# Attention and routed experts on one core: token pieces in two buffers, other heads for the steps of the next batch, and another order of the exponentials

**Profiler page.** The page is one execution under the profiler, slowest core; times in us unless marked ns, Lnnn a source line. Parts: engine busy times, 40 slices in busy tenths (PEclk is TensorE's granted clock), DMA queues, the critical chain, the costliest instruction groups (busy, mean ns, idle before and its releaser), DMA issues. The chain is left out here.

```text
span 1066.1 us, 23693 instructions
## 1 busy us (share of the span) xinstructions
PE 919.6 (86%) x6288; PEld 838.9 (79%) x6288; DVE 690.9 (65%) x1846; ACT 668.2 (63%) x1699; POOL 691.6 (65%) x1045
## 2 busy tenths in 40 slices
PE   4889898988898979797979797979798986999986
PEld 4788887878787878686868686868687875898985
DVE  5656566767675757666767666666757564867675
ACT  5767676766665666666666666666767664154643
POOL 3866475757576666667575747585848575577676
PEclk9999999999998999999999899999999997999998
DMA  6567565434342434333323333333333344889693
GB/s 189 117 146 174 128 141 130 108 56 105 58 99 48 96 65 96 65 84 71 85 67 86 75 79 82 78 82 68 85 72 82 59 88 123 254 269 320 185 296 120
DMA packets 255653, 123.38 MB, mean 116 GB/s; under 512 B 213740, under 2 KB 235487, under 8 KB 255584
## 3 DMA queue, kind: packets, MB, share of 16 engines
q1 hardware_dynamic: 244864, 101.18, 40.8%
q0 software_dynamic: 8064, 21.25, 5.4%
q10 hardware_dynamic: 2656, 0.14, 0.2%
HBM read 39.87 MB, written 33.63 MB: 69 GB/s over the span
## 5 line engine op out<-in xcount | busy, mean ns | idle before, releaser
L495 POOL TENSOR_TENSOR pn<-prob,rinv 128x333 f32<-128x333 f32 x256 | 185.5, 749 | 261.3 <-DVE rinv L1058 260.7
L502 POOL TENSOR_TENSOR pl<-pn,ph 128x333 f16<-128x333 f32 x256 | 202.2, 812 | 0.0
L651 ACT ACTIVATE ph<-prob,rinv 128x333 f16<-128x333 f32 x256 | 133.0, 568 | 30.2 <-DVE rinv L1058 27.4
L856 DVE SCALAR_TENSOR_TENSOR v_lo<-ps_g,vscale,v_hi 128x512 f16<-128x512 f32 (+1 forms) x96 | 71.9, 749 | 119.8 <-ACT v_hi L643 119.6
L657 ACT ACTIVATE prob<-ps_s,nmax 128x333 f32<-128x333 f32 x128 | 69.0, 539 | 108.3 <-DVE nmax L862 108.2
L1221 PE MATMUL ps_k<-ln_hi,w_hi 128*128 128x334 f32 x256 | 88.0, 344 | 41.6 <-POOL ln_lo L444 38.6
L842 DVE SCALAR_TENSOR_TENSOR k_lo<-ps_k,vecs,k_hi 128x334 fp32r<-128x334 f32 x128 | 72.2, 564 | 65.2 <-ACT k_hi L628 63.7
L1221 PE MATMUL ps_ar<-pth,v_hi 128*128 128x256 f16 (+1 forms) x384 | 106.9, 278 | 1.2 <-DVE o_lo L1022 1.2
L628 ACT ACTIVATE k_hi<-ps_k,vecs 128x334 fp32r<-128x334 f32 x128 | 69.2, 541 | 58.8 <-PE ps_k L1221 58.1
L1221 PE MATMUL ps_ar<-pth,v_lo 128*128 128x256 f16 (+1 forms) x384 | 105.1, 274 | 0.0
L1221 PE MATMUL ps_ar<-ptl,v_hi 128*128 128x256 f16 (+1 forms) x384 | 104.9, 273 | 0.0
(11 more groups left out here) (387 smaller groups left out, 3234.2 us busy)
## 6 DMA issues: line engine op xcount, KB each, us to landing
xin<-by_first SPq DMA_DIRECT2D x32, 130.0 KB, 3.3
xin<-by_second SPq DMA_DIRECT2D x14, 260.0 KB, 4.0
x_all<-in_x_dram SPq DMA_DIRECT2D x7, 512.0 KB, 3.9
rows_turned<-x2t_hi SPq DMA_DIRECT2D x13, 256.0 KB, 2.4
rows_turned<-x2t_lo SPq DMA_DIRECT2D x13, 256.0 KB, 2.4
w_hi<-rows_turned SPq DMA_DIRECT2D x13, 256.0 KB, 3.1
w_lo<-rows_turned SPq DMA_DIRECT2D x13, 256.0 KB, 3.6
x_all<-by_first SPq DMA_DIRECT2D x12, 260.0 KB
```

The lines of the kernel that those rows point to most:

```text
L495: pool.tensor_tensor(pn[:, i, 0:KEYS], prob[:, h % 2, i, 0:KEYS], rinv[:, h % 2, i:i + 1].to_broadcast([P, KEYS]), ALU.mult).then_inc(norm ...
L502: pool.tensor_tensor(pl[:, h % 2, i, 0:KEYS], pn[:, i, 0:KEYS], ph[:, h % 2, i, 0:KEYS], ALU.subtract).then_inc(pl_ready, 1)
L651: act.activation(ph[:, par, i, 0:KEYS], prob[:, par, i, 0:KEYS], ACT.Identity, scale=rinv[:, par, i:i + 1]).then_inc(ph_ready, 1)
L856: dve.scalar_tensor_tensor(out=v_lo[0:rows, half, j, :], in0=ps_v[0:rows, :], scalar=vscale[0:rows, 0:1], in1=v_hi[0:rows, half, j, :], op ...
```

**Timings so far.**

| | us |
|---|---|
| median of 3 runs | 1068.31 (1066.63 to 1073.54) |
| profiled execution | 1067.82 |
| its span, first to last instruction | 1066.1 |
| mean granted clock of TensorE in it | 0.957 |
| PE busy in the span | 919.6 |

**Computes.**

```python
# per batch: cross attention with 8 heads of 128, keys and values from media and tokens
xn, ln = layernorm(ctx, gamma_media, beta_media), layernorm(layernorm(x), gamma_lat, beta_lat)
q = (ln @ Wq + bq) * 128 ** -0.5
k, v = split(concat(xn, ln) @ Wkv + bkv)
out = softmax(q @ k.T) @ v            # per head
x = x + tanh(g_xattn) * (out @ Wo + bo)
# then a gated layer with 8 experts, of which 2 are chosen per token, and a shared one
h = layernorm(x)
x = x + tanh(g_ffn) * (routed_experts(h) + shared_expert(h))
```

**Patch.**

- `ln_hi` and `ln_lo` get a second buffer; batch b uses buffer b mod 2 (argument `q` of the step functions). ln_hi of a batch waits for the readers of the batch two before it.
- The steps of the token chain of batch b+1 move to other heads of b (`LATER`; `FIRST` in batch 0): reciprocal deviations in h0, z in h1 and h2, the transposes in h3 and h4, ln_hi and ln_lo in h5, the next media rows are loaded in h3. Statistics of batch b+2 are taken in h6 and aggregated in h7.
- Value groups 0 and 1 of b+1 are made in h6 and h7, groups 2 to 5 in h0, h2, h3 and h5 (batches 0 and 1 differ: `VG_FIRST`). h1 and h4 have none. Group 0 waits for ln_lo of its batch.
- The bank of `ps_ar` that held the sums (`rsum`, `rraw`) becomes `ps_x`. The routing matmuls and transposes and the token transposes write it; the sums lie behind the scores in `ps_s[0]`. The waits on the exponentials in `turn2`, `route2` and `count2`, and those of the scores on the routing, go; waits among the users of `ps_x` come.
- ACT does both exponentials ahead of k_hi and q_hi; DVE does the reciprocal ahead of the low part of k.
- SP loads the rest of x in batch 0 two pieces a step instead of one.
- The loop covers two batches a turn, five turns.

```diff
-VG_AT = {7: 0, 0: 1, 1: 2, 2: 3, 3: 4, 4: 5}
+FIRST = dict(recip=1, z0=2, z12=3, turn0=4, turn1=5, hi=6, lo=6, media=4)
+LATER = dict(recip=0, z0=1, z12=2, turn0=3, turn1=4, hi=5, lo=5, media=3)
+VG_FIRST = {0: 1, 1: 2, 2: 3, 3: 4, 5: 5}
+VG_LATER = {0: 2, 2: 3, 3: 4, 5: 5}
...
+def _when(b):
...
+    return FIRST if isinstance(b, int) and b == 0 else LATER
...
+def _value_group(b, h):
...
+    early = isinstance(b, int)
+    if h >= 6:
+        g = h - 7 if early and b == 0 else h - 6
+        return (b + 1, g) if g >= 0 and _live(b + 1, BATCH) else None
+    at = VG_FIRST if early and b < 2 else VG_LATER
+    return (b, at[h]) if h in at and _live(b, BATCH) else None
...
+        rsum, rraw = ps_s[0][:, KPAD:KPAD + TT], ps_s[0][:, KPAD + TT:KPAD + 2 * TT]
...
-        ps_av = ps_ar[:, 0, :]
-        rsum = ps_ar[:, 1, 0:2 * TT].rearrange("p (q i) -> p q i", q=2)
-        rraw = ps_ar[:, 1, 2 * TT:4 * TT].rearrange("p (q i) -> p q i", q=2)
+        ps_av, ps_x = ps_ar[:, 0, :], ps_ar[:, 1, :]
...
                         keep_turned(b)
-                    if h == 5 and _live(b + 2, BATCH):
+                    if b == 0 and 2 * h < REST:
+                        for n in range(2 * h, min(2 * h + 2, REST)):
+                            rest_of_x(n)
+                    if h == _when(b)["media"] and _live(b + 2, BATCH):
                         next_media(b)
-                    if b == 0 and h < REST:
-                        rest_of_x(h)
                     if b == 1:
...
-                if h == 2 and _live(b + 1, BATCH):
+                if h == _when(b)["recip"] and _live(b + 1, BATCH):
...
-                if h == 6 and _live(b + 1, BATCH):
-                    tokens_lo(b + 1)
+                if h == _when(b)["lo"] and _live(b + 1, BATCH):
+                    tokens_lo(b + 1, 1 - q)
...
-            def tokens_hi(b):
+            def tokens_hi(b, q):
...
-                _wait(act, qk_projected, 2 * HEADS * b)
-                _wait(act, v_projected, VGROUPS * b)
-                act.activation(ln_hi[:, :, :], lnf[:, :, :], ACT.Copy).then_inc(lnhi_ready, 1)
+                _wait(act, qk_projected, 2 * HEADS * (b - 1))
+                _wait(act, v_projected, VGROUPS * (b - 1))
+                act.activation(ln_hi[:, q, :, :], lnf[:, :, :], ACT.Copy).then_inc(lnhi_ready, 1)
...
                 if _live(s, STEPS):
-                    if h == 6 and _live(b + 1, BATCH):
-                        turned_tokens(b + 1, 1)
                     exponentials(s, h, 0)
+                    exponentials(s, h, 1)
                 if _live(s + 1, STEPS):
                     k_part(s + 1, (h + 1) % 2, (h + 1) % HEADS)
-                if _live(s, STEPS):
-                    exponentials(s, h, 1)
-                if _live(s + 1, STEPS):
                     q_part(s + 1, (h + 1) % 2, (h + 1) % HEADS)
...
                     copy_info(b)
-                if h == 6 and _live(b + 1, BATCH):
-                    tokens_hi(b + 1)
+                if h == _when(b)["hi"] and _live(b + 1, BATCH):
+                    tokens_hi(b + 1, 1 - q)
                 if _live(s, STEPS):
...
                     turned2(b)
-                bv = b + 1 if h == 7 else b
-                if h in VG_AT and _live(bv, BATCH):
-                    v_piece(bv, VG_AT[h])
-                if h == 5 and _live(b + 1, BATCH):
-                    turned_tokens(b + 1, 0)
+                if _value_group(b, h):
+                    v_piece(*_value_group(b, h))
+                for c in range(FC):
+                    if h == _when(b)["turn%d" % c] and _live(b + 1, BATCH):
+                        turned_tokens(b + 1, c)
                 if h == 6 and _live(b - 1, ROUTED):
...
                     exponentials2(b)
-                if h == 3 and _live(b + 1, BATCH):
+                if h == _when(b)["z0"] and _live(b + 1, BATCH):
                     normalise(b + 1, 0)
-                if h == 4 and _live(b + 1, BATCH):
+                if h == _when(b)["z12"] and _live(b + 1, BATCH):
                     normalise(b + 1, 1)
...
                     ranks(b)
+                if _live(s, STEPS):
+                    if h == 1 and isinstance(b, int) and b == 0:
+                        dve.wait_ge(bn_ready, 7)
+                        dve.wait_ge(rstd_ready, 1)
+                    if h == 7 and _live(b + 2, BATCH):
+                        dve.wait_ge(bn_ready, 3 * b + 10)
+                        dve.wait_ge(rstd_ready, b + 2)
+                    dve.wait_ge(exp_ready, 2 * s + 2)
+                    _wait(dve, pl_ready, TT * (s - 1))
+                    dve.reciprocal(rraw, rsum).then_inc(rinv_ready, 1)
+                    dve.wait_ge(rinv_ready, 2 * s + 1)
+                    dve.tensor_scalar(rinv[:, h % 2, :], rraw, LIFT, None, ALU.mult).then_inc(rinv_ready, 1)
+                    if h == 1 and isinstance(b, int) and b == 0:
+                        aggregate(b + 1)
+                    if h == 7 and _live(b + 2, BATCH):
+                        aggregate(b + 2)
                 if _live(s + 1, STEPS):
                     k_part(s + 1, (h + 1) % 2, (h + 1) % HEADS)
-                if _live(s, STEPS):
-                    if h == 1 and _live(b + 1, BATCH):
-                        dve.wait_ge(bn_ready, 3 * b + 7)
-                        dve.wait_ge(rstd_ready, b + 1)
-                    dve.wait_ge(exp_ready, 2 * s + 2)
-                    _wait(dve, pl_ready, TT * (s - 1))
-                    dve.reciprocal(rraw[:, h % 2, :], rsum[:, h % 2, :]).then_inc(rinv_ready, 1)
-                    dve.wait_ge(rinv_ready, 2 * s + 1)
-                    dve.tensor_scalar(rinv[:, h % 2, :], rraw[:, h % 2, :], LIFT, None, ALU.mult).then_inc(rinv_ready, 1)
-                    if h == 1 and _live(b + 1, BATCH):
-                        aggregate(b + 1)
-                if _live(s + 1, STEPS):
                     q_part(s + 1, (h + 1) % 2, (h + 1) % HEADS)
...
                     selected(b)
-                if h == 6 and _live(b + 1, BATCH):
-                    tokens_lo(b + 1)
+                if h == _when(b)["lo"] and _live(b + 1, BATCH):
+                    tokens_lo(b + 1, 1 - q)
                 if h == 7 and _live(b - 1, ROUTED):
                     turned2_lo(b)
-                bv = b + 1 if h == 7 else b
-                if h in VG_AT and _live(bv, BATCH):
-                    v_piece(bv, VG_AT[h])
+                if _value_group(b, h):
+                    v_piece(*_value_group(b, h))
                 if h == 0 and second:
...
                     better_group(b)
-                if h == 0 and _live(b + 1, BATCH):
+                if h == 0 and isinstance(b, int) and b == 0:
                     statistics(b + 1)
+                if h == 6 and _live(b + 2, BATCH):
+                    statistics(b + 2)
                 if h == 2 and first:
...
-            def turn_tokens(b, c, bank=ps_v):
+            def turn_tokens(b, c, bank=ps_x):
...
-                if c == 0:
-                    _wait(pe, vlo_ready, VGROUPS * b)
-                elif bank is ps_v:
-                    pe.wait_ge(tok_scaled, 2 * FC * b + 2)
+                if c == 0 and _live(b - 4, ROUTED):
+                    pe.wait_ge(ordered, ORDERED * (b - 4) + 6)
+                elif c == 0 and _live(b - 3, ROUTED):
+                    pe.wait_ge(logits2, b - 2)
+                elif bank is ps_x:
+                    pe.wait_ge(tok_scaled, 2 * FC * b + 2 * c)
...
-                product(ps_qa[:, 0:TOK], [(wq(w_hi, c, h), wq(w_lo, c, h), ln_hi[:, c, 0:TOK], ln_lo[:, c, 0:TOK])
+                product(ps_qa[:, 0:TOK], [(wq(w_hi, c, h), wq(w_lo, c, h), ln_hi[:, q, c, 0:TOK], ln_lo[:, q, c, 0:TOK])
                                           for c in range(FC)]).then_inc(qk_projected, 1)
...
-            def project_v(b, g):
+            def project_v(b, g, q):
                 half, j = divmod(g, 3)
                 if g == 0:
-                    pe.wait_ge(tok_scaled, 2 * FC * (b + 1))
+                    pe.wait_ge(lnlo_ready, FC * (b + 1))
+                if isinstance(b, int) and b == 0 and g == 0:
+                    pe.wait_ge(tok_scaled, 2 * FC)
                 else:
...
                 j0, j1 = (j * P, (j + 1) * P) if j < 2 else (TOK, KEYS)
-                product(ps_v[0:j1 - j0, :], [(ln_hi[:, c, j0:j1], ln_lo[:, c, j0:j1], wv(w_hi, c, half), wv(w_lo, c, half))
+                product(ps_v[0:j1 - j0, :], [(ln_hi[:, q, c, j0:j1], ln_lo[:, q, c, j0:j1], wv(w_hi, c, half), wv(w_lo, c, half))
...
-            def turn2(b, s):
+            def turn2(b):
...
                 pe.wait_ge(z2_ready, TT * b)
-                pe.wait_ge(exp_ready, 2 * s + 2)
                 for c in range(FC):
...
-            def count2(b, s):
+            def count2(b):
...
                     pe.wait_ge(consts, 7)
+                if _live(b - 2, ROUTED):
+                    pe.wait_ge(logits2, b - 1)
                 pe.wait_ge(paired, PAIRED * (b - 3) + 2)
```

(70 more changed lines are left out.)

76 lines of the change are left out of this document (37 added, 39 removed).

**Outcome.** New time over old: 0.9517, so faster.

The changed kernel takes 1018.36 us (median of 4 runs, 1014.95 to 1019.27) against 1068.65 for the kernel before, also over 4 runs: ratio 0.9517, 95% interval 0.9478 to 0.9557. The profiled execution has a span of 1015.8 us.

The account below looks back on a forecast made before the run. TensorE work was taken as the floor, its waits as the prize. Batches of 52.4 us instead of 55.15 save 33 over twelve, plus 7.5 and 2.1 at the ends: 42.6 off, 1025 us; 8-in-10 range 1004 to 1054.

Parts of the forecast that it names:

- pn of h3 after the start of h3: Start of GpSimd's run: 4.36 us before the change, taken as 4.0 after it, ends 3.8 and 4.4.
- GpSimd's run with ln_lo: GpSimd from pn of h3 through the row copy, 19.15 us without waiting for anybody, then ln_lo itself, 0.88.
- group 0 after the start of h3: Value group 0 in h6 waits for GpSimd's ln_lo and can start 24.15 us after h3 starts.
- idle ahead of group 0: In h6 TensorE arrives 18.9 us after the start of h3 and idles 5.25 us until ln_lo is done.
- price of the half clock: After the idle in h6 TensorE runs at half clock, costing 2.3 us, ends 1.5 and 3.1.
- h7, h0, h1, h2 together: Routing matmuls in their own bank and moved value groups make these four steps 22.95 us, 7.0 shorter.
- batches 0 to 2: GpSimd has no sends there, so its run is shorter: 1, 3 and 3.5 us gained.
- the order of the exponentials: Both exponentials ahead of k_hi and q_hi, reciprocal ahead of k_lo: cost zero, ends -0.4 and +0.6 per short step.
- the loop's edge: Loop body doubled to two batches: an edge costs at most 0.1 us in h0, with half as many edges.
- hold each other up: Rival, 12%: GpSimd's pn and pl hold VectorE's pick in h4, delaying rinv of h5; 1069 us, no change.
- The low clock: Rival, 3%: TensorE stays at half clock from group 0 to the end of h7; 1107 us, slower.
- PE becomes the only bound: Rival, 8%: GpSimd's run doesn't gate group 0, so a batch is TensorE's 44.8 us of work; 932 us.

Follow-up runs that it names:

- the kernel with the copies in h5: Changed kernel plus two GpSimd row copies that nothing reads, in h5 of batches 2 to 14, inside GpSimd's run from pn of h3 to ln_lo: 1052.7 us.
- the kernel with the waits back: Changed kernel with TensorE's waits on the exponentials put back ahead of token turns, routing and counting: 1040.3 us.
- 944.4: Changed kernel with ln_lo wholly on VectorE and GpSimd's deviations and routing-group mask moved from h5 to h4: 944.4 us, ratio 0.8840.
- the kernel with the old groups: Changed kernel with only the value groups put back to their former heads (group 0 in h7, 1 to 5 in h0 to h4): 991.4 us.

**Why the prediction was right, point by point.**

**The sum.** 1025 was forecast, 1018.4 measured. Step by step (measured values are means over batches 3 to 14):

| term of the prediction | forecast | measured |
|---|---|---|
| pn of h3 after the start of h3 | 4.0 | 3.78 |
| GpSimd's run with ln_lo | 20.03 | 20.25 |
| group 0 after the start of h3 | 24.15 | 24.16 |
| idle ahead of group 0 | 5.25 | 4.93 |
| price of the half clock | 2.3 | 2.1 |
| h7 after h3 | 29.45 | 29.27 |
| h7, h0, h1, h2 together | 22.95 | 22.87 |
| batch | 52.4 | 52.13 |
| batches 0 to 2 | 7.5 | 11.9 |

The price of the clock is read from the stretch from group 0 to h7: batch 9 takes 518.60 - 514.19 = 4.41 instead of 3.0, a price of 1.4; the mean is 5.11, a price of 2.1. The mechanism is shown, not only consistent: the run lengthened by 2.12 us moves group 0 by 2.12, the same work elsewhere doesn't, and ln_lo taken out of the run, or put earlier in it, gives the time back. That group 0's date agrees to 0.01 us is luck: pn came 0.22 earlier than forecast, and the run was 0.22 longer.

**Mis-sized: batches 0 to 2.** They gave 3.1, 3.6 and 5.3 us, where 1, 3 and 3.5 were forecast. The new idles are 1.84 us (batch 0), 0.1 and 1.08, where 2.3, 0.6 and 1.8 were forecast: 1.7 of the 4.4 too little. The rest fits the clock: the kernel before was at half clock for 3.4 us from 66.5, 114.3 and 165.5, and the changed kernel is at full clock from 32 to 199 us. The estimate took no clock stretch out. In batch 0 the clock decides, and by luck of the execution: in the kernel with the copies in h5, whose batch 0 has the same instructions, h2 and h7 are at half clock and it lasts 50.46 us, no less than the 50.2 of before. For batches 1 and 2 no experiment separates the two.

**Mis-sized: the order of the exponentials, "cost zero".** The forecast weighed it on the short steps alone. It counts at another place, the start of GpSimd's run: 0.63 us earlier (4.41 to 3.78 on the mean), of which the term "I take 4.0" held 0.36. That is 7.6 of the 11.2 us over twelve batches. Another 3.4 lies in the first three, 2.0 of it in h7 of batch 0, which is at half clock with the old order and not in the changed kernel.

**Wrong in its reason, with little cost: the loop's edge.** The prediction has it that "a loop edge costs no more than that" (0.1 us). With two batches in the body, VectorE of the changed kernel idles for 2.4 to 2.6 us at an edge, and ScalarE for 2.1 and 2.4 at two of the four. The changed kernel hardly pays; with the waits for the exponential still in PE's h0 it would have lost about 11 us (the excess of h0 at the four edges of the kernel with the waits back: 1.7, 3.3, 3.1 and 3.1).

**The rivals.** VectorE and GpSimd did not hold each other up for long: the pick that took 2.16 us took 0.55 and 0.77, and from batch 3 on pn of h4 and h5 was never released by rinv. VectorE's timeline of batch 9 shows a hold of one GpSimd instruction at most:

```profile
500.59 0.55 DVE L940 TENSOR_TENSOR pick<-gsum 128x2 f32<-128x2 f32 x1
501.06 0.77 DVE L941 TENSOR_TENSOR pick<-gsum 128x2 f32<-128x2 f32 x1
...
512.06 1.05 DVE L899 SCALAR_TENSOR_TENSOR shift<-mv,rstd 128x2 f32 x1 [3.33 <-POOL rstd L436]
```

The last one starts with GpSimd's row copy (512.06, 1.03 us, above) and ends with it; in batch 3, where it starts 0.13 us ahead of the copy, it takes 0.18. That agrees with the rule of the Trainium skill (SBUF — State Buffer, Who interferes with whom) that the second to issue is blocked until the first ends; the 2.16 of the kernel before stays unexplained. The low clock lasted 3.4 or 6.8 us, as forecast. That PE becomes the only bound was priced at 932 and set aside, since the run "has no foreign wait that could be taken out". True of the run, but its last results can be taken out of it: 944.4.

**Where the gain went.** The prediction held the two numbers that decide the part that loses, and didn't put them together: h7 starts at 24.94 today, and ln_lo would be ready at 24.15. Left at its old head, group 0 would have met no wait. The move to h6 created the 5 us idle and the half clock behind it, for 7.1 us less in h7 to h2, of which 4.9 were to be had without the move (29.98 less the 49.77 - 24.65 = 25.1 of the kernel with the old groups).

**What to carry to other kernels.**

Follow the slowest queue to the last result it issues, and note when that result is ready: whoever is moved ahead of this date waits, whatever engine does the work. Price the parts of a change one by one against that date, since one part can give back half of what the others win. When the first wait is removed, look at once for the next instruction that asks the same queue for a result: here there were three in a row (ln_lo, rstd, the mask), with the product for ties behind them, and taking out the second alone gained nothing.
